# An eight-core conditioned transformer block: one PSUM sum kept open, bias rows as bf16 parts, routing in PSUM, time angle on GpSimd, and new instruction orders

## Chip, cores, metric

One Trainium2 chip, 8 cores. Each core does 2 of 16 batch elements; nothing is exchanged. The time is that of the slowest core, in device microseconds.

## The reference, cut

```python
# x: (16, 128, 128); per batch element:
x = rotate(x, theta, phi)                                  # pairs of columns
h = gelu(x @ down_W.T + down_b)                            # adapter, width 32
h = where(valid, h @ expert_W[idx].T + expert_b[idx], h) + domain_emb[idx]
x = layernorm(h @ up_W.T + up_b + x) * gamma + beta
scale, shift = split(silu(sin_emb(t)) @ W_ada + b_ada)
x = ln(x) * (1 + scale) + shift
q, k, v = x @ Wq + bq, x @ Wk + bk, x @ Wv + bv            # 16 heads of 8
probs = softmax(where(mask, -inf, q @ k.T / sqrt(8) + attention_bias))
x = x + (probs @ v) @ Wo + bo                              # z2
h = ln(x) * g2 + beta2
x = x + gelu2(h @ W1 + b1) @ W2 + b2                       # z3, width 512
h = ln(x) * ln_g + ln_b
h = instance_norm_over_tokens(h) * softplus(g_style) + b_style   # style from the subject's embedding
gates = top2(softmax(h @ router_w)), renormalised          # 8 experts
y = sum_e gates[e] * (relu(h @ exp_w1[e] + exp_b1[e]) @ exp_w2[e] + exp_b2[e])
return x + y
```

## The kernel before

Every engine runs one program written out by hand, with semaphores between them, so the order of the calls in each engine's list is the order of its work. Three stages follow one another for the two batch elements of a core, with the second element's work laid between the first one's: adapter and first norms, attention in eight steps of four heads, then feed-forward, style norm, routing and eight experts. Each expert product is taken as three bf16 products (high and low parts of weights and of activations), all eight experts are computed for every token, and the low parts of the weights are made on GpSimd, those of the hidden values on GpSimd and DVE in turn. After the attention sum (`attended`) has been closed and read for its norm, `output_start` builds the same sum again in the same PSUM region, with the row for `b2` added, so that the feed-forward products can be accumulated on it. That row and the attention row are made by the `PAIR` product and copied to SBUF by ScalarE. The lists of orders are at the end of each engine's block and are not printed here where they are long.

Of the kernel before, what the change touches and what calls it, by code (L numbers as in the profile page):

```python
# [29 lines left out]
E = 8  # L30
UNITS = NB * E
NSUB, SE, SH = 32, 64, 128
PARTS = 72
# [13 lines left out]
def table(*columns):  # L47
# [12 lines left out]
    ("hyp_b1", 1), ("hyp_b2", 1), ("sty_b1", 1), ("sty_g", 1), ("sty_b", 1), ("bv0", 2), ("head4", HG),  # L60
# [10 lines left out]
    ("sty_w2", 2 * D), ("pick", E), ("b1_rep", 128), ("b2_rep", D), ("row_pair", D), ("ones", S))  # L71
# [3 lines left out]
def build(nc, xT, bias, mask, vecs, mats, smls, experts, out):  # L75
    with ExitStack() as ctx:
# [18 lines left out]
        def sml(n, rows, j=0, w=None):  # L95
# [12 lines left out]
                                       "angles_t", "trig_t", "emb")]  # L108
        idc, valid, invalid = [sb(n, [128, NB]) for n in ("idc", "valid", "invalid")]
# [13 lines left out]
        rows_sb = sb("rows_sb", [2, D])  # L123
# [28 lines left out]
        pick = sb("pick", [PARTS, E], BF16)  # L152
# [5 lines left out]
        lead, tied, ahead = [sb(n, [128, NB, E, E]) for n in ("lead", "tied", "ahead")]  # L158
        rank, rexp = [sb(n, [128, NB, E]) for n in ("rank", "rexp")]
# [29 lines left out]

        def weight(b):  # L190
            return P[5 + b][:, 416:416 + E]

        Q, K, V = (P[3][:, 0:S], P[7][:, 0:S]), (P[4][:, 0:S], side(1)), (main(0), main(1))
        CHOSEN, EBIAS, WCOMB, ADA = P[1][0:A, 0:NB * A], P[2][0:A, 128:128 + NB], P[2][:, 0:D], P[4][:, 0:2 * NB]
        STY, PAIR, CTX_TURNED = P[7], P[7][0:2, 256:256 + D], P[4][:, 0:S]
# [13 lines left out]
        def ff_bank(b, part):  # L209
# [12 lines left out]
                             "p_picked", "p_passed")]  # L222
        p_trig, p_trig_t, p_emb, p_downs, p_down, p_turns, p_turn = [
# [59 lines left out]
        def _(pool):  # L283
# [8 lines left out]

            def identity():
                pool.wait_ge(s_early, 16)
                pool.tensor_copy(ident_bf[:, :], ident).then_inc(p_bf, 1)
# [5 lines left out]
            def biases():  # L301
# [4 lines left out]
                pool.tensor_copy(bias_f[:, 128:], sml("b2_rep", PARTS)).then_inc(p_parts, 1)  # L306
# [38 lines left out]

            constants()
            identity()
            masked()
            inverse_root(0, 0)
            inverse_root(1, 0)  # L350
            inverse_root(0, 1)
            biases()
            inverse_root(1, 1)
            weights1_low(0)
            weights1_low(1)
            weights2_low(0)
            weights1_low(2)
            weights1_low(3)
            weights1_low(4)
            inverse_root(2, 0)  # L360
            weights1_low(5)
            weights2_low(1)
            inverse_root(3, 0)
            weights1_low(6)
            weights2_low(2)
            inverse_root(4, 0)
            weights1_low(7)
            inverse_root(2, 1)
            hidden_low(0)
            weights2_low(3)  # L370
            hidden_low(2)
            inverse_root(3, 1)
            weights2_low(4)
            inverse_root(4, 1)
            hidden_low(4)
            hidden_low(6)
            weights2_low(5)
            weights2_low(6)
            weights2_low(7)
# [6 lines left out]
        def _(act):  # L386
# [12 lines left out]
            def time_sines():  # L399
                act.wait_ge(p_t, 9)  # L400
                act.activation(trig_t[:, :], angles_t[:, :], ACT.Sin).then_inc(p_trig_t, 1)
# [119 lines left out]
            queries(0, 3)  # L521
            values(0)
            exps(0)
            style_third_out()
            exps(1)
            turned_high(0)
            exps(2)
            style_values()
            turned_high(1)
            exps(3)  # L530
            turned_high(2)
            queries(1, 0)
            turned_high(3)
            style_exp()
            queries(1, 1)
            queries(1, 2)
            queries(1, 3)
            values(1)
            exps(4)
            context_turned(0)  # L540
            style_log()
            exps(5)
            tables("exp_and_others")
            turned_high(4)
            ff_in(0)
            exps(6)
            gate(0, 0)
            turned_high(5)
# [27 lines left out]
        def _(pe):  # L576
# [64 lines left out]
            def style_products():  # L641
# [3 lines left out]
                pe.matmul(PAIR, vec("bv0"), mat("Wo"), start=True, stop=False)  # L645
                pe.matmul(PAIR, mat_sb[0:2, MAT["ident"][0]:MAT["ident"][0] + 2], sml("row_pair", 2), start=False, stop=True)
# [88 lines left out]
            def attended_start(b):  # L735

                pe.wait_ge(p_style, 3)
                pe.matmul(main(b), x2T[:, b, :], ident, start=True, stop=False)
                pe.matmul(main(b), sml("ones", 1), rows_sb[0:1, :], start=False, stop=False)
# [39 lines left out]
            def ff_down(b, part):  # L779
                pe.wait_ge(s_ff, b * 2 + part + 1)  # L780
                for c in range(part * (FC // 2), (part + 1) * (FC // 2)):
                    ins = pe.matmul(main(b), ff[:, b, c, :], mat("W2", c * 128, 128), start=False, stop=(c == FC - 1))  # L782
# [65 lines left out]
            subject()  # L848
            adapter_chosen()
            adapter_bias()  # L850
            adapter_turn(0)
            adapter_down(0)
            adapter_up()
            adapter_down(1)
            adapter_out(0)
            embedding_products()
            style_first()
            adapter_turn(1)
            style_second()
            adapter_out(1)  # L860
            turn_normed(0)
            masks(0)
            masks(1)
            project_k(0)
            project_q(0)
            project_v(0)
            scores(0)
            scores(1)
            masks(2)
            style_third()  # L870
            scores(2)
            transposes(0)
            masks(3)
            style_products()
            scores(3)
            transposes(1)
            transposes(2)
            turn_normed(1)
            context(0)
            masks(4)  # L880
            masks(5)
            project_v(1)
            project_q(1)
            project_k(1)
            transposes(3)
            context(1)
            scores(4)
            context(2)
            context(3)
            scores(5)  # L890
            turn_context(0)
            masks(6)
            attended_start(0)
            masks(7)
            attended(0)
            transposes(4)
            scores(6)
            transposes(5)
            ff_bias(0)
            turn_ff(0)  # L900
            scores(7)
            ff_up(0, 0)
            ff_up(0, 1)
            output_start(0)
            transposes(6)
            ff_down(0, 0)
            ff_down(0, 1)
            context(4)
            transposes(7)
            context(5)  # L910
            ff_bias(1)
            context(6)
            turn_style(0)
            pe.wait_ge(p_idle, 1)
            pe.wait_ge(s_max, STEPS * 2)
            filler(P[0][:, :], 1)
            context(7)
# [12 lines left out]
            output_start(1)  # L930
# [3 lines left out]
            expert_down(0)  # L934
# [3 lines left out]
            expert_down(1)  # L938
            expert_up(7)
            expert_down(2)  # L940
            expert_down(3)
            router(1)
            expert_up(8)
            expert_up(9)
            expert_down(4)
            expert_up(10)
            expert_up(11)
            expert_down(5)
            expert_down(6)
            expert_up(12)  # L950
            expert_down(7)
            expert_up(13)
            expert_down(8)
            expert_down(9)
            expert_up(14)
# [9 lines left out]
        def _(dve):  # L965
# [33 lines left out]

            def time_angle(n):  # L1000

                if n > 1:
                    dve.wait_ge(p_t, n - 1)
                if n == 1:
                    dve.wait_ge(p_idf, 1)
                    ins = dve.tensor_scalar(steps_t[:, :], idf[:, NB:2 * NB], 0.01, 4000.0, ALU.mult, ALU.mult)
                elif n == 2:
                    ins = dve.tensor_scalar(angle_t[:, :], steps_t[:, :], vec("freq"), None, ALU.mult)
                elif n == 3:
                    ins = dve.scalar_tensor_tensor(turns_t[:, :], angle_t[:, :], 1.0 / TWO_PI, vec("half_turns"), ALU.mult, ALU.add)  # L1010
                elif n == 4:
                    ins = dve.tensor_scalar(whole_t[:, :], turns_t[:, :], ROUND, ROUND, ALU.add, ALU.subtract)
                elif n == 5:
                    ins = dve.scalar_tensor_tensor(left0_t[:, :], whole_t[:, :], -C1, angle_t[:, :], ALU.mult, ALU.add)
                elif n == 6:
                    ins = dve.scalar_tensor_tensor(left1_t[:, :], whole_t[:, :], -C2, left0_t[:, :], ALU.mult, ALU.add)
                elif n == 7:
                    ins = dve.scalar_tensor_tensor(left2_t[:, :], whole_t[:, :], -C3, left1_t[:, :], ALU.mult, ALU.add)
# [583 lines left out]
```

## Time and profile before

| | |
|---|---|
| median of 3 runs | 77.79 us (77.14 to 77.88) |
| the profiled execution | 77.19 us, its span 75.4 us (cores 74.2 to 75.4) |
| PE busy | 64.7 us (86%) |
| DVE, ScalarE, GpSimd busy | 53.0, 45.8, 37.1 us |
| chain that ended last | PE 73%, DVE 11%, DMA 6%, issue 4%, POOL 2% |
| PE busy from 44 to 61 us | 16.18 of 17.00 us |
| PE busy from 31 to 44 us; DVE; ScalarE | 12.57; 10.50; 9.01 of 13.00 us |
| the nine time-angle operations on DVE | 0.15 to 0.22 us each, from 4.57 to 7.23 us |
| ACT_TABLE_LOAD | 4 times, mean 1283 ns |

The span is the profiler's time from the first to the last instruction of the slowest core; the device time is somewhat longer. The chain is followed back from the last instruction. "issue" is time in which an engine waited for nothing that the profile shows. The granted clock of TensorE is near full in every slice.

### The profile page before, as it was taken

What the parts mean: (1) busy time and instruction counts of PE and PEld (TensorE: products, weight loads), DVE (VectorE), ACT (ScalarE), POOL (GpSimd) and SP (SyncE); (2) the same over time, 40 slices, a digit from 0 to 9 for tenths busy, and PEclk for the clock granted to TensorE, in tenths of its full rate; (3) what the DMA queues carried; (4) which work ended last, traced back from release to release, by engine and by line L of the source; (5) the groups of instructions that cost most, each with busy time, mean ns of one, the idle gap of its engine ahead of it and who ended that gap; (6) DMA issues with size and microseconds to landing.
All of it is one profiled execution on the core that took longest, in us unless ns stands there. A gap on an engine that the chain in (4) does not pass through costs nothing.

```text
span 75.4 us, 2042 instructions; the slowest of 8 cores (74.2 to 75.4 us)
## 1 busy us (share of the span) xinstructions
PE 64.7 (86%) x685; PEld 51.1 (68%) x685; DVE 53.0 (70%) x225; ACT 45.8 (61%) x142; POOL 37.1 (49%) x55
## 2 busy tenths in 40 slices
PE   0009999899999999999999999999999929999970
PEld 0008469474255786466895589899999829999960
DVE  4299558641696978939879877837898999633960
ACT  0611904527599798999983108897966926849000
POOL 7110403209845999029109935637599991324100
PEclk9999999999999999999999999999999999999999
DMA  0998999999999994000000000000000000010001
GB/s 14 245 148 220 267 332 346 296 361 324 353 299 319 350 356 176 0 0 0 0 9 4 0 0 0 0 9 0 0 0 9 0 0 0 4 43 0 0 0 35
DMA packets 3057, 8.52 MB, mean 113 GB/s; under 512 B 472, under 2 KB 1440, under 8 KB 2792
## 3 DMA queue, kind: packets, MB, share of 16 engines
q1 hardware_dynamic: 2820, 8.07, 34.7%
q10 hardware_dynamic: 228, 0.33, 1.7%
q8 instruction: 5, 0.08, 0.4%
q14 instruction: 4, 0.03, 0.1%
HBM read 8.27 MB, written 0.13 MB: 111 GB/s over the span
## 4 chain that ended last, share of the span: by engine, by line
PE 73%; DVE 11%; DMA 6%; issue 4%; POOL 2%; ACTq 1%; DVEq 0%
PE bank L696 11%; DMA sml_sb<-in_smls 6%; PE bank L812 5%; PE bank L813 5%; PE bank L843 5%; PE bank L845 5%; PE bank L844 5%; PE bank L814 5%; PE bank L712 4%; PE bank L689 3%; PE bank L775 3%; PE bank L782 3%; PE bank L839 2%; DVE pT_low L1200 2%; POOL rstd L328 2%
## 5 line engine op out<-in xcount | busy, mean ns | idle before, releaser
L503 ACT ACTIVATE hide<-bank,vec_sb 128x128 f32<-128x128 f32 x64 | 17.6, 382 | 6.2 <-PE bank L814 4.1
L328 POOL TENSOR_TENSOR rstd<-mv,neghalf 128x1 f32<-128x1 f32 x8 | 4.8, 598 | 18.0 <-DVE mv L1148 18.0
L344 POOL TENSOR_TENSOR hide_low<-hide 128x512 bf16<-128x512 f32 x8 | 8.7, 1100 | 8.0 <-ACT hide L503 8.0
L843 PE MATMUL bank<-w_sb,hide 128*128 128x128 bf16 x64 | 11.7, 219 | 0.0
L845 PE MATMUL bank<-w_sb,hide_low 128*128 128x128 bf16 x64 | 11.6, 219 | 0.0
L844 PE MATMUL bank<-w_low,hide 128*128 128x128 bf16 x64 | 11.6, 217 | 0.0
L813 PE MATMUL bank<-hT,w_low 128*128 128x128 bf16 x64 | 11.6, 220 | 0.0
L812 PE MATMUL bank<-hT,w_sb 128*128 128x128 bf16 x64 | 11.6, 220 | 0.0
L814 PE MATMUL bank<-hT_low,w_sb 128*128 128x128 bf16 x64 | 11.5, 217 | 0.0
L463 ACT ACTIVATE probs<-negs,negmax 128x128 f32<-128x128 f32 x32 | 10.2, 392 | 1.2 <-DVE negmax L1191 1.1
L696 PE MATMUL bank<-k_bd,q_g 128*128 128x512 f32 x16 | 10.2, 737 | 0.3 <-DVE k_bd L1177 0.2
L1191 DVE CUSTOM_DVE_ANT_0 negs<-bank,bias_sb 128x128 f32<-128x128 f32 x32 | 7.4, 286 | 2.7 <-PE bank L696 2.4
L1326 DVE SCALAR_TENSOR_TENSOR acc<-bank,gates,acc 128x128 f32<-128x128 f32 x16 | 5.5, 345 | 3.9 <-PE bank L845 3.7
L336 POOL TENSOR_TENSOR w_low<-w_sb 128x512 bf16<-128x512 f32 x8 | 8.2, 1037 | 0.0
L332 POOL TENSOR_TENSOR w_low<-w_sb 128x512 bf16<-128x512 f32 x8 | 8.2, 1038 | 0.0
L1316 DVE TENSOR_TENSOR hide_low<-hide 128x512 bf16<-128x512 f32 x8 | 6.7, 840 | 0.1
L812 PEld LDWEIGHTS bank<-hT,w_sb 128*128 128x128 bf16 x64 | 6.3, 98 | 0.1
L393 ACT ACT_TABLE_LOAD x4 | 5.1, 1283 | 1.9 <-issue 1.9
L843 PEld LDWEIGHTS bank<-w_sb,hide 128*128 128x128 bf16 x64 | 6.2, 97 | 0.0
L844 PEld LDWEIGHTS bank<-w_low,hide 128*128 128x128 bf16 x64 | 6.2, 97 | 0.0
L813 PEld LDWEIGHTS bank<-hT,w_low 128*128 128x128 bf16 x64 | 6.1, 96 | 0.0
L814 PEld LDWEIGHTS bank<-hT_low,w_sb 128*128 128x128 bf16 x64 | 6.1, 96 | 0.0
(206 smaller groups left out, 159.4 us busy)
## 6 DMA issues: line engine op xcount, KB each, us to landing
w_sb<-in_experts SPq DMA_DIRECT2D x8, 512.0 KB, 16.9
bias_sb<-in_bias SPq DMA_DIRECT2D x2, 1024.0 KB, 11.3
mat_sb<-in_mats SPq DMA_DIRECT2D x1, 516.0 KB, 16.0
mat_sb<-in_mats SPq DMA_DIRECT2D x1, 256.0 KB, 5.4
sml_sb<-in_smls SPq DMA_DIRECT2D x1, 254.2 KB
mat_sb<-in_mats ACTq DMA_DIRECT2D x1, 240.0 KB, 3.1
mat_sb<-in_mats SPq DMA_DIRECT2D x1, 192.0 KB, 5.6
mat_sb<-in_mats SPq DMA_DIRECT2D x1, 160.0 KB, 6.2
```

Source lines behind the costliest of these rows:

```text
L332: pool.tensor_tensor(w1_low[:, e, :], w_sb[:, e, 0:FF], high(w_sb[:, e, 0:FF]), ALU.subtract).then_inc(s_w1_pool, 1)
L336: pool.tensor_tensor(w2_low[:, e, :], w_sb[:, e, FF:], high(w_sb[:, e, FF:]), ALU.subtract).then_inc(s_w2_pool, 1)
L344: pool.tensor_tensor(hide_low[:, slot, :], hide[:, slot, :], high(hide[:, slot, :]), ALU.subtract).then_inc(s_hl_pool, 1)
L463: ins = act.activation(probs[:, b, h, :], negs[:, b, h, :], ACT.Exp, scale=-1.0, bias=negmax[:, b, h:h + 1])
L503: ins = act.activation(hide[:, slot, col], up_bank(n)[:, col], ACT.Relu, bias=vec("exp_b1", e * FC + c, 1))
L696: pe.matmul(score_bank(s)[:, :], q_g[:, b, g, :], k_bd[:, b, :, :].rearrange("p j k -> p (j k)"), start=False, stop=True).then_inc(s_score, 1)
L812: pe.matmul(bank[:, col], high(w_sb[:, e, col]), high(hT[:, b, :]), start=True, stop=False)
L813: pe.matmul(bank[:, col], w1_low[:, e, col], high(hT[:, b, :]), start=False, stop=False)
L814: ins = pe.matmul(bank[:, col], high(w_sb[:, e, col]), hT_low[:, b, :], start=False, stop=True)
L843: pe.matmul(down_bank(n), high(hide[:, slot, tok]), high(w2), start=False, stop=False)
L844: pe.matmul(down_bank(n), high(hide[:, slot, tok]), w2_low[:, e, col], start=False, stop=False)
L845: ins = pe.matmul(down_bank(n), hide_low[:, slot, tok], high(w2), start=False, stop=(c == FC - 1))
```

## The change

- The PSUM group of `main(b)` is not rebuilt: `output_start` is gone, the feed-forward products accumulate on the attention sum that stands there, with `skip_group_check`. `turn_ff` becomes a matmul with `is_transpose`.
- The rows `bo` and `b2` join the table of bf16 parts made on GpSimd (three parts of each row, picked by a one-hot column), and are added by one bf16 matmul each. The products `PAIR` and their copy go. The row `bv @ Wo` is replaced by adding `bv` as a bias where ScalarE copies the turned context.
- Routing: the differences of the logits and the ranks lie in PSUM, and one operand is read from the logits in PSUM.
- The time angle is computed on GpSimd (12 instructions in place of 9 on DVE).
- ScalarE loads the gelu table right after the first sines, does both adapter gelus, and loads the silu table again for the time sines and silu: five table loads in place of four. The style values, exponential and logarithm come before the first softmax.
- All engines get new orders.

```diff
 PE
             def attended_start(b):
-                pe.wait_ge(p_style, 3)
+                pe.wait_ge(p_pick, 1)
+                pe.wait_ge(p_bias, 2)
                 pe.matmul(main(b), x2T[:, b, :], ident, start=True, stop=False)
-                pe.matmul(main(b), sml("ones", 1), rows_sb[0:1, :], start=False, stop=False)
+                pe.matmul(main(b), pick[:, E + 1:E + 2].to_broadcast([PARTS, S]), bias_p[:, 128:], start=False, stop=False)
...
-            def output_start(b):
-                pe.matmul(main(b), x2T[:, b, :], ident, start=True, stop=False)
-                pe.matmul(main(b), ctxT[:, b, :], mat("Wo"), start=False, stop=False)
-                pe.matmul(main(b), sml("ones", 2), rows_sb[:, :], start=False, stop=False)
...
             def ff_down(b, part):
+                if part == 0:
+                    pe.matmul(main(b), pick[:, E:E + 1].to_broadcast([PARTS, S]), bias_p[:, 128:], start=False, stop=False, skip_group_check=True)
                 pe.wait_ge(s_ff, b * 2 + part + 1)
...
             def style_products():
-                pe.matmul(PAIR, vec("bv0"), mat("Wo"), start=True, stop=False)
-                pe.matmul(PAIR, mat_sb[0:2, MAT["ident"][0]:MAT["ident"][0] + 2], sml("row_pair", 2), start=False, stop=True)
...
             def turn_ff(b):
-                pe.transpose(side(b), nrm3[:, b, :], ident).then_inc(s_tf, 1)
+                pe.matmul(side(b), nrm3[:, b, :], ident, start=False, stop=True, is_transpose=True, skip_group_check=True
+                          ).then_inc(s_tf, 1)
 ACT
             def style_values():
-                act.activation(rows_sb[:, :], PAIR, ACT.Copy).then_inc(p_style, 1)
...
             def context_turned(b):
-                act.activation(ctxT[:, b, :], CTX_TURNED, ACT.Copy).then_inc(s_ctxT, 1)
+                act.activation(ctxT[:, b, :], CTX_TURNED, ACT.Identity, bias=vec("bv")).then_inc(s_ctxT, 1)
...
             tables("silu_and_others")
             sines()
-            time_sines()
-            subject_out()
-            time_silu()
             tables("gelu_and_others")
             adapter_hidden(0)
+            adapter_hidden(1)
+            tables("silu_and_others")
+            subject_out()
+            time_sines()
+            time_silu()
             style_first_out()
-            adapter_hidden(1)
             tables("natural_log_exp_and_others")
+            style_second_out()
+            style_third_out()
             queries(0, 0)
             queries(0, 1)
-            style_second_out()
             queries(0, 2)
+            style_values()
+            style_exp()
+            style_log()
             queries(0, 3)
-            values(0)
+            tables("exp_and_others")
             exps(0)
...
 POOL: time_angle(1..10) as on DVE before, with the products by C1, C2, C3 as instructions of their own
+            weights2_low(0)
+            weights1_low(0)
+            inverse_root(1, 1)
             biases()
...
 DVE
-                    dve.tensor_tensor(lead[:, b, :, :], logit[:, b, :].unsqueeze(1).to_broadcast([128, E, E]),
+                    dve.tensor_tensor(lead(b), lg(b).unsqueeze(1).to_broadcast([128, E, E]),
                                       logit[:, b, :].unsqueeze(2).to_broadcast([128, E, E]), ALU.subtract).then_inc(s_lead, 1)
...
             mixture_in(1)
             mixture_low(1)
-            gated_sum(2)
+            hidden_low(5)
+            gated_sum(3)
             logits(1)
             route(1, 0)
+            route(1, 1)
             logit_max(1)
-            route(1, 1)
             route(1, 2)
-            gated_sum(3)
             route(1, 3)
             route_weight(1)
+            gated_sum(4)
             route_sum(1)
             route_share(1)
             route_gates(1)
-            hidden_low(5)
-            gated_sum(4)
+            gated_sum(5)
             hidden_low(7)
```

## Rows read from the trace of the kernel before

**Rows 1.** The chain that ended last: start us, us, engine, output, line

```profile
31.86 0.41 PE bank L739 x2
...
48.38 0.22 PE bank L767 x2
48.61 0.22 PE bank L768 x2
48.83 0.41 PE bank L769 x2
```

**Rows 2.** Timeline, DVE and PE: start us, us, instruction, [idle before <- releaser]

```profile
57.23 0.96 DVE L1275 SCALAR_TENSOR_TENSOR tied<-lead,vec_sb 128x64 f32<-128x64 f32 x1
...
60.71 0.94 DVE L1316 TENSOR_TENSOR hide_low<-hide 128x512 bf16<-128x512 f32 x1
...
61.76 0.22 PE L839 MATMUL bank<-bias_p,pick 72*128 72x128 bf16 x1 [1.57 <-issue]
```

**Rows 3.** Timeline, ScalarE in the head

```profile
7.72 1.28 ACT L393 ACT_TABLE_LOAD   x1
```

More of the change, by code:

```diff
@@ L32 @@
 NSUB, SE, SH = 32, 64, 128
-PARTS = 72
+ROWS = E + 2
+PARTS = 64 + ROWS
 LN_EPS, IN_EPS = 1e-5, 1e-8
@@ L70 @@
     ("up_w", D), ("expert_b", A), ("domain_emb", A), ("ident32", A), ("subj", SE), ("hyp_w1", SH),
-    ("sty_w2", 2 * D), ("pick", E), ("b1_rep", 128), ("b2_rep", D), ("row_pair", D), ("ones", S))
+    ("sty_w2", 2 * D), ("pick", ROWS), ("b1_rep", 128), ("rows_rep", D))
 SML_LATE = SML["hyp_w1"][0]
@@ L108, in build @@
                                        "angles_t", "trig_t", "emb")]
+        turned0_t, turned1_t, turned2_t = [sb(f"turned{n}_t", [128, NB]) for n in range(3)]
         idc, valid, invalid = [sb(n, [128, NB]) for n in ("idc", "valid", "invalid")]
@@ L151, in build @@
         bias_p = sb("bias_p", [PARTS, 128 + D], BF16)
-        pick = sb("pick", [PARTS, E], BF16)
+        pick = sb("pick", [PARTS, ROWS], BF16)
         up_t, ff = [sb(n, [128, NB, FC, S]) for n in ("up_t", "ff")]
@@ L157, in build @@
         logit = sb("logit", [128, NB, E])
-        lead, tied, ahead = [sb(n, [128, NB, E, E]) for n in ("lead", "tied", "ahead")]
-        rank, rexp = [sb(n, [128, NB, E]) for n in ("rank", "rexp")]
+        tied, ahead = [sb(n, [128, NB, E, E]) for n in ("tied", "ahead")]
+        rexp = sb("rexp", [128, NB, E])
         logmax, weights, share = [sb(n, [128, NB]) for n in ("logmax", "weights", "share")]
@@ L188, in lg, with rank, lead @@
             return P[5 + b][:, 400:400 + E]
+        def rank(b):
+            return P[5 + b][:, 408:408 + E]
         def weight(b):
             return P[5 + b][:, 416:416 + E]
+        def lead(b):
+            return P[5 + b][:, 0:E * E].rearrange("p (e f) -> p e f", e=E)
         Q, K, V = (P[3][:, 0:S], P[7][:, 0:S]), (P[4][:, 0:S], side(1)), (main(0), main(1))
         CHOSEN, EBIAS, WCOMB, ADA = P[1][0:A, 0:NB * A], P[2][0:A, 128:128 + NB], P[2][:, 0:D], P[4][:, 0:2 * NB]
-        STY, PAIR, CTX_TURNED = P[7], P[7][0:2, 256:256 + D], P[4][:, 0:S]
+        STY, CTX_TURNED = P[7], P[4][:, 0:S]
         def score_bank(s):
@@ L222, in build @@
                              "p_picked", "p_passed")]
+        p_tt = sem("p_tt")
         p_trig, p_trig_t, p_emb, p_downs, p_down, p_turns, p_turn = [
@@ L291, in constants, with time_angle @@
                 pool.memset(v_high[:, :, :, HD:HD + 1], 1.0).then_inc(p_vones, 1)
+            def time_angle(n):
+                if n > 1:
+                    pool.wait_ge(p_t, n - 1)
+                if n == 1:
+                    pool.wait_ge(p_idf, 1)
+                    ins = pool.tensor_scalar(steps_t[:, :], idf[:, NB:2 * NB], 0.01, 4000.0, ALU.mult, ALU.mult)
+                elif n == 2:
+                    ins = pool.tensor_scalar(angle_t[:, :], steps_t[:, :], vec("freq"), None, ALU.mult)
+                elif n == 3:
+                    ins = pool.tensor_scalar(turns_t[:, :], angle_t[:, :], 1.0 / TWO_PI, vec("half_turns", 0, 1), ALU.mult, ALU.add)
+                elif n == 4:
+                    ins = pool.tensor_scalar(whole_t[:, :], turns_t[:, :], ROUND, ROUND, ALU.add, ALU.subtract)
+                elif n == 5:
+                    pool.tensor_scalar(turned0_t[:, :], whole_t[:, :], -C1, None, ALU.mult).then_inc(p_tt, 1)
+                    pool.tensor_scalar(turned1_t[:, :], whole_t[:, :], -C2, None, ALU.mult).then_inc(p_tt, 1)
+                    ins = pool.tensor_scalar(turned2_t[:, :], whole_t[:, :], -C3, None, ALU.mult)
+                elif n == 6:
+                    pool.wait_ge(p_tt, 1)
+                    ins = pool.tensor_tensor(left0_t[:, :], turned0_t[:, :], angle_t[:, :], ALU.add)
+                elif n == 7:
+                    pool.wait_ge(p_tt, 2)
+                    ins = pool.tensor_tensor(left1_t[:, :], turned1_t[:, :], left0_t[:, :], ALU.add)
+                elif n == 8:
+                    ins = pool.tensor_tensor(left2_t[:, :], turned2_t[:, :], left1_t[:, :], ALU.add)
+                elif n == 9:
+                    ins = pool.tensor_scalar(left3_t[:, :], left2_t[:, :], vec("half", 0, 1), PI_LO, ALU.add, ALU.min)
+                else:
+                    ins = pool.tensor_scalar(angles_t[:, :], left3_t[:, :], -PI_LO, None, ALU.max)
+                ins.then_inc(p_t, 1)
             def identity():
@@ L305, in biases @@
                 pool.tensor_scalar(bias_f[:, 0:128], sml("b1_rep", PARTS), 0.5, None, ALU.mult).then_inc(p_parts, 1)
-                pool.tensor_copy(bias_f[:, 128:], sml("b2_rep", PARTS)).then_inc(p_parts, 1)
+                pool.tensor_copy(bias_f[:, 128:], sml("rows_rep", PARTS)).then_inc(p_parts, 1)
                 pool.wait_ge(p_parts, 2)
@@ L344, in hidden_low @@
                 pool.tensor_tensor(hide_low[:, slot, :], hide[:, slot, :], high(hide[:, slot, :]), ALU.subtract).then_inc(s_hl_pool, 1)
+            time_angle(1)
             constants()
+            time_angle(2)
+            time_angle(3)
+            time_angle(4)
+            time_angle(5)
+            time_angle(6)
+            time_angle(7)
+            time_angle(8)
+            masked()
+            time_angle(9)
+            inverse_root(0, 0)
             identity()
-            masked()
-            inverse_root(0, 0)
+            time_angle(10)
             inverse_root(1, 0)
             inverse_root(0, 1)
+            weights2_low(0)
+            weights1_low(0)
+            inverse_root(1, 1)
             biases()
-            inverse_root(1, 1)
-            weights1_low(0)
+            weights2_low(1)
             weights1_low(1)
-            weights2_low(0)
+            weights2_low(2)
             weights1_low(2)
+            weights2_low(3)
             weights1_low(3)
+            weights2_low(4)
             weights1_low(4)
+            weights2_low(5)
             inverse_root(2, 0)
+            weights2_low(6)
             weights1_low(5)
-            weights2_low(1)
+            weights1_low(6)
+            weights2_low(7)
             inverse_root(3, 0)
-            weights1_low(6)
-            weights2_low(2)
+            weights1_low(7)
             inverse_root(4, 0)
-            weights1_low(7)
             inverse_root(2, 1)
             hidden_low(0)
-            weights2_low(3)
             hidden_low(2)
             inverse_root(3, 1)
-            weights2_low(4)
+            hidden_low(4)
             inverse_root(4, 1)
-            hidden_low(4)
             hidden_low(6)
-            weights2_low(5)
-            weights2_low(6)
-            weights2_low(7)
             hidden_low(8)
@@ L399, in time_sines @@
             def time_sines():
-                act.wait_ge(p_t, 9)
+                act.wait_ge(p_t, 10)
                 act.activation(trig_t[:, :], angles_t[:, :], ACT.Sin).then_inc(p_trig_t, 1)
@@ L508, in _ @@
             sines()
-            time_sines()
-            subject_out()
-            time_silu()
             tables("gelu_and_others")
             adapter_hidden(0)
+            adapter_hidden(1)
[3 more added lines that the diff above has]
+            time_silu()
             style_first_out()
-            adapter_hidden(1)
             tables("natural_log_exp_and_others")
+            style_second_out()
+            style_third_out()
             queries(0, 0)
             queries(0, 1)
-            style_second_out()
             queries(0, 2)
+            style_values()
+            style_exp()
+            style_log()
             queries(0, 3)
-            values(0)
+            tables("exp_and_others")
             exps(0)
-            style_third_out()
             exps(1)
             turned_high(0)
+            values(0)
             exps(2)
-            style_values()
             turned_high(1)
+            queries(1, 0)
             exps(3)
             turned_high(2)
-            queries(1, 0)
+            queries(1, 1)
             turned_high(3)
-            style_exp()
-            queries(1, 1)
             queries(1, 2)
+            exps(4)
+            exps(5)
+            context_turned(0)
             queries(1, 3)
+            exps(6)
+            turned_high(4)
             values(1)
[L539 to L544, printed above, removed]
             ff_in(0)
-            exps(6)
+            turned_high(5)
             gate(0, 0)
-            turned_high(5)
             gate(0, 1)
@@ L671, in project_q @@
                 if b == 1:
-                    pe.wait_ge(p_style, 3)
+                    pe.wait_ge(p_style, 2)
                 pe.matmul(Q[b], mat("Wq"), x2T[:, b, :], start=True, stop=True).then_inc(s_q, 1)
@@ L846, in expert_down @@
                 ins.then_inc(s_ed, 1)
-            subject()
             adapter_chosen()
             adapter_bias()
+            adapter_down(0)
             adapter_turn(0)
-            adapter_down(0)
             adapter_up()
@@ L855, in _ @@
             adapter_out(0)
+            adapter_turn(1)
+            subject()
+            adapter_out(1)
+            style_first()
             embedding_products()
-            style_first()
-            adapter_turn(1)
             style_second()
-            adapter_out(1)
             turn_normed(0)
             masks(0)
+            style_third()
+            project_q(0)
+            project_k(0)
+            style_products()
             masks(1)
-            project_k(0)
-            project_q(0)
-            project_v(0)
             scores(0)
             scores(1)
+            turn_normed(1)
             masks(2)
-            style_third()
+            masks(3)
             scores(2)
             transposes(0)
-            masks(3)
-            style_products()
+            project_v(0)
+            project_v(1)
+            project_k(1)
+            transposes(1)
             scores(3)
-            transposes(1)
+            masks(4)
+            project_q(1)
+            masks(5)
             transposes(2)
-            turn_normed(1)
+            scores(4)
             context(0)
[L880 to L884, printed above, removed]
             transposes(3)
             context(1)
-            scores(4)
+            scores(5)
+            masks(6)
             context(2)
             context(3)
-            scores(5)
+            scores(6)
             turn_context(0)
-            masks(6)
             attended_start(0)
+            attended(0)
             masks(7)
-            attended(0)
             transposes(4)
-            scores(6)
             transposes(5)
+            scores(7)
+            turn_ff(0)
             ff_bias(0)
-            turn_ff(0)
-            scores(7)
             ff_up(0, 0)
             ff_up(0, 1)
-            output_start(0)
             transposes(6)
@@ L907, in _ @@
             ff_down(0, 1)
+            transposes(7)
             context(4)
-            transposes(7)
             context(5)
             ff_bias(1)
-            context(6)
-            turn_style(0)
             pe.wait_ge(p_idle, 1)
@@ L916, in _ @@
             filler(P[0][:, :], 1)
+            turn_style(0)
+            context(6)
             context(7)
@@ L929, in _ @@
             ff_up(1, 1)
-            output_start(1)
+            expert_down(0)
             expert_up(4)
@@ L933, in _ @@
             ff_down(1, 1)
-            expert_down(0)
+            expert_down(1)
             expert_up(5)
@@ L941, in _ @@
             expert_down(3)
+            expert_down(4)
             router(1)
@@ L944, in _ @@
             expert_up(9)
-            expert_down(4)
+            expert_down(5)
             expert_up(10)
             expert_up(11)
-            expert_down(5)
             expert_down(6)
@@ L951, in _ @@
             expert_down(7)
+            expert_down(8)
             expert_up(13)
-            expert_down(8)
+            expert_up(14)
             expert_down(9)
-            expert_up(14)
             expert_up(15)
@@ L998, in angle @@
                 ins.then_inc(p_a, 1)
[L1000 to L1018, printed above, removed]
-                elif n == 8:
-                    ins = dve.tensor_tensor(left3_t[:, :], left2_t[:, :], vec("half"), ALU.add)
-                else:
-                    ins = dve.tensor_scalar(angles_t[:, :], left3_t[:, :], PI_LO, -PI_LO, ALU.min, ALU.max)
-                ins.then_inc(p_t, 1)
             def one_of_subjects():
@@ L1116, in style_gain @@
             def style_gain():
-                dve.wait_ge(p_style, 3)
+                dve.wait_ge(p_style, 2)
                 dve.wait_ge(p_soft, 3)
@@ L1251, in mixture_in @@
                 dve.wait_ge(s_h3c, b + 1)
-                dve.wait_ge(p_style, 3)
+                dve.wait_ge(p_style, 2)
                 dve.tensor_scalar(hT[:, b, :], main(b), rstd[:, 4, b:b + 1], style_b[:, b:b + 1], ALU.mult, ALU.add).then_inc(s_hT, 1)
@@ L1274, in route @@
                     dve.wait_ge(s_lead, b + 1)
-                    dve.scalar_tensor_tensor(tied[:, b, :, :], lead[:, b, :, :], 0.0, vec("before").rearrange("p (e f) -> p e f", e=E),
+                    dve.scalar_tensor_tensor(tied[:, b, :, :], lead(b), 0.0, vec("before").rearrange("p (e f) -> p e f", e=E),
                                              ALU.is_ge, ALU.mult).then_inc(s_tied, 1)
@@ L1278, in route @@
                     dve.wait_ge(s_tied, b + 1)
-                    dve.scalar_tensor_tensor(ahead[:, b, :, :], lead[:, b, :, :], 0.0, tied[:, b, :, :], ALU.is_gt, ALU.max
+                    dve.scalar_tensor_tensor(ahead[:, b, :, :], lead(b), 0.0, tied[:, b, :, :], ALU.is_gt, ALU.max
                                              ).then_inc(s_ahead, 1)
@@ L1282, in route @@
                     dve.wait_ge(s_ahead, b + 1)
-                    dve.tensor_reduce(rank[:, b, :], ahead[:, b, :, :], AX.X, ALU.add).then_inc(s_rank, 1)
+                    dve.tensor_reduce(rank(b), ahead[:, b, :, :], AX.X, ALU.add).then_inc(s_rank, 1)
             def route_weight(b):
@@ L1287, in route_weight @@
                 dve.wait_ge(s_rexp, b + 1)
-                dve.scalar_tensor_tensor(weight(b), rank[:, b, :], 2.0, rexp[:, b, :], ALU.is_lt, ALU.mult).then_inc(s_weight, 1)
+                dve.scalar_tensor_tensor(weight(b), rank(b), 2.0, rexp[:, b, :], ALU.is_lt, ALU.mult).then_inc(s_weight, 1)
             def route_sum(b):
@@ L1329, in _ @@
             constants()
+            identities()
             angle(1)
-            identities()
+            clamped()
             angle(2)
-            clamped()
+            validity()
+            chosen_fours()
             angle(3)
-            one_of_subjects()
-            chosen_fours()
-            angle(4)
-            validity()
-            angle(5)
-            time_angle(1)
-            valid_fours()
-            angle(6)
-            time_angle(2)
-            angle(7)
-            adapter_picked()
-            time_angle(3)
-            chosen_expert()
-            time_angle(4)
-            valid_expert()
+            valid_fours()
+            angle(4)
+            adapter_picked()
+            angle(5)
+            angle(6)
+            invalidity()
+            angle(7)
+            chosen_expert()
+            valid_expert()
+            down_swapped(0)
+            one_of_subjects()
+            down_turned(0)
             turn_swapped(0)
-            time_angle(5)
-            down_swapped(0)
-            time_angle(6)
+            down_swapped(1)
             turn_matrix(0)
-            time_angle(7)
-            down_turned(0)
-            time_angle(8)
-            invalidity()
-            time_angle(9)
+            turn_swapped(1)
             adapter_row()
-            down_swapped(1)
             adapter_passed()
+            adapter_sum()
+            turn_matrix(1)
             down_turned(1)
-            turn_swapped(1)
-            adapter_sum()
             adapter_weights()
-            turn_matrix(1)
             stats(0, 0)
@@ L1370, in _ @@
             centred(0)
-            modulation(0)
             scaled(0)
@@ L1375, in _ @@
             small_scales()
-            modulation(1)
             normed(1, 0)
             stats(0, 1)
+            moments(0, 1)
+            modulation(0)
+            centred(1)
+            modulation(1)
             modulated(0)
+            scaled(1)
             keys(0)
-            moments(0, 1)
-            centred(1)
-            maxima(0)
-            scaled(1)
-            maxima(1)
-            values_low(0)
             stats(1, 1)
-            maxima(2)
             moments(1, 1)
             normed(1, 1)
+            maxima(0)
+            maxima(1)
+            modulated(1)
+            maxima(2)
             turned_low(0)
+            keys(1)
             maxima(3)
-            modulated(1)
+            values_low(0)
             turned_low(1)
-            keys(1)
+            maxima(4)
             turned_low(2)
             turned_low(3)
-            maxima(4)
+            maxima(5)
             context_sums(0)
+            style_gain()
             context_scaled(0)
-            maxima(5)
+            maxima(6)
             stats(2, 0)
-            style_gain()
             moments(2, 0)
             normed(2, 0)
-            values_low(1)
-            maxima(6)
-            turned_low(4)
             maxima(7)
             style_scales()
+            turned_low(4)
             ff_gated(0, 0)
+            values_low(1)
             ff_gated(0, 1)
@@ L1421, in _ @@
             moments(4, 0)
+            style_mean(0)
+            context_sums(1)
             deviation(0)
-            context_sums(1)
-            style_mean(0)
+            style_offset(0)
             context_scaled(1)
-            style_offset(0)
             style_centred(0)
@@ L1431, in _ @@
             stats(2, 1)
+            route(0, 0)
             moments(2, 1)
-            route(0, 0)
-            logit_max(0)
             route(0, 1)
             route(0, 2)
+            logit_max(0)
             normed(2, 1)
@@ L1444, in _ @@
             ff_gated_whole(1)
+            gated_sum(0)
             stats(3, 1)
             moments(3, 1)
+            residual(1)
             hidden_low(3)
-            residual(1)
             normed(3, 1)
-            gated_sum(0)
+            gated_sum(1)
             stats(4, 1)
@@ L1471, in _ @@
             route_gates(1)
-            hidden_low(5)
-            gated_sum(4)
+            gated_sum(5)
             hidden_low(7)
-            gated_sum(5)
+            gated_sum(6)
             hidden_low(9)
             hidden_low(11)
-            gated_sum(6)
             gated_sum(7)
             gated_sum(8)
+            hidden_low(13)
             gated_sum(9)
             gated_sum(10)
-            hidden_low(13)
             gated_sum(11)
+            hidden_low(15)
             gated_sum(12)
-            hidden_low(15)
             gated_sum(13)
@@ L1544 @@
         "sty_g": col(g["L3_cond_sty_b2"][:D]), "sty_b": col(g["L3_cond_sty_b2"][D:]),
-        "bv0": _np.stack([g["L2_cond_bv"], _np.zeros(D, f32)], axis=1),
+        "bv": col(g["L2_cond_bv"]),
         "head4": (p[:, None] // HD % HG == _np.arange(HG)[None, :]).astype(f32),
@@ L1568 @@
         "hyp_w1": g["L3_cond_hyp_w1"], "sty_w2": g["L3_cond_sty_w2"],
-        "pick": thrice(_np.eye(E, dtype=f32)), "b1_rep": thrice(g["L2_cond_b1"].reshape(FC, 128)), "b2_rep": thrice(g["L3_cond_exp_b2"]),
-        "row_pair": _np.stack([g["L2_cond_bo"], g["L2_cond_b2"]]), "ones": _np.ones((2, S), f32),
+        "pick": thrice(_np.eye(ROWS, dtype=f32)), "b1_rep": thrice(g["L2_cond_b1"].reshape(FC, 128)),
+        "rows_rep": thrice(_np.concatenate([g["L3_cond_exp_b2"], g["L2_cond_b2"].reshape(1, D), g["L2_cond_bo"].reshape(1, D)])),
     }
```

9 lines of the change are left out of this document (3 added, 6 removed).

## The prediction

> From about 44 us to 73 us this kernel is bound by TensorE: the chain of waits is almost only matmuls there, back to back, broken by one hole. Time taken off TensorE in that stretch comes off the end directly; before it, work hops between PE, DVE and ScalarE and less comes through.
>
> What leaves TensorE: for each batch element the second opening of the output sum, 0.22 + 0.22 + 0.41 = 0.85 us, and the float32 row product of 0.41 us, against two bf16 bias products of about 0.06 us each [rows 1]. That is 1.14 us each. The second element's share lies in the bound stretch and counts in full; the first element's lies in the mixed stretch, as do the pair product's 0.5 us, and I count 0.7 us for both together.
>
> The hole: TensorE stood 1.57 us before the bias product of an expert's down projection, just until the DVE had made that hidden remainder at 60.71 to 61.65, which sat behind the whole routing of the second element, with 0.96 us for one small comparison alone [rows 2]. The new order puts this remainder ahead of the routing, and the comparisons read PSUM. I count 1.2 us, since the gates come later than they could and something else may end the wait.
>
> The head: the gelu table load ended at 9.00 us, where the adapter's first gelu began [rows 3], and nine small time-angle operations leave the DVE ahead of the adapter sum. Against this stands a fifth table load of 1.28 us, and the modulation now waits for sine and silu behind it. The first scores also get the style work ahead of them on ScalarE. Net 0.5 us.
>
> Sum: 1.14 + 0.7 + 1.2 + 0.5 = 3.5 us, from 77.8 to 74.3 us.
>
> The strongest way to the other side: the silu reload with the style values, exponential, logarithm and exp table in front of the first softmax delays attention by about 2 us, and GpSimd's remainders, moved earlier, slow the DVE's attention work by 2 us more, so that the end comes at 78.6 us.
>
> I predict 74.3 us, 72.8 to 76.3; chances 0.88 faster by over 1%, 0.07 within 1%, 0.05 slower.

## The result, and the profile after

The changed kernel takes 79.66 us (78.59 to 80.23) against 77.79 us (77.14 to 77.88): ratio 1.0177, 95% interval 1.0104 to 1.0251. It is slower, where 74.3 us was forecast. Times are medians over all runs, while ratios and intervals are taken from the fast runs alone (for the changed kernel 78.59 and 79.51 us, without 79.81 and 80.23 us). The profiled execution took 78.59 us, its span is 76.8 us. The page of the changed kernel, from its first part:

```profile
span 76.8 us, 2017 instructions; the slowest of 8 cores (75.3 to 76.8 us)
PE 62.0 (81%) x669; PEld 49.3 (64%) x669; DVE 50.9 (66%) x216; ACT 47.4 (62%) x142; POOL 40.1 (52%) x67
PE   0005699169999999998975986999999999999970
```

PE works 2.7 us less than the 64.7 us of before and the span is still 1.4 us longer. The slice with a 1 (about 13.4 to 15.4 us) is a hole in the head that the kernel before does not have. The rows that end such waits, in the waits of PE in the changed kernel (engine, line, released by: us in total, times, longest):

```profile
PE bank L678 <- DMA sml_sb<-in_smls: 2.2, 1, 2.2
PE bank L640 <- DMA sml_sb<-in_smls: 1.1, 1, 1.1
```

In its timeline for PE (start us, us, instruction, [idle before <- releaser]) the long wait stands in front of the first style product, and the work behind it in PE's order, the embedding product and the turn of the normed input, stands behind it:

```profile
12.95 0.79 PE L673 MATMUL bank<-wcomb,hid 33*128 33x128 f32 x2
15.93 0.59 PE L678 MATMUL bank<-sty,sml_sb 64*128 64x2 f32 x2 [2.19 <-DMA sml_sb<-in_smls]
16.45 1.01 PE L703 MATMUL bank<-emb,mat_sb 128*128 128x2 f32 x4
17.32 0.57 PE L683 MATMUL bank<-sty,mat_sb 128*128 128x2 f32 x2
17.75 0.45 PE L708 MATMUL bank<-mat_sb,nrm 128*128 128x128 f32 x1
```

`turn_normed(0)` (L708) reads a tile that DVE began at 14.95 us; it ran at 17.75 us. In the kernel before the same turn ran at 14.15 us.

Where the time went, by three marks in the timelines of all eight cores (medians over the cores, us). The first mark is the start of the first attention scores, the second the first expert product with a low weight part, the third the start of the last gated sum.

| kernel | first scores | first expert product | last gated sum | scores to expert | expert to last |
|---|---|---|---|---|---|
| before | 16.95 | 43.98 | 72.81 | 26.84 | 28.82 |
| changed | 20.84 | 47.48 | 73.70 | 26.58 | 26.22 |

The head lost 3.9 us and the expert stage gained 2.6 us. The 0.3 us between the attention stages is no more than the kernel before shows by itself: with its table padded to 80 rows it takes 26.59 us there.

From the changed kernel's timeline of DVE, the rows that answer to [rows 2]: the comparison takes 0.22 us, and the hidden remainder of the fifth down product (60.24 us) stands ahead of the routing. No wait in front of a down product is left in the waits of PE.

```profile
60.24 0.68 DVE L1334 TENSOR_TENSOR hide_low<-hide 128x512 bf16<-128x512 f32 x1
61.55 0.22 DVE L1293 SCALAR_TENSOR_TENSOR tied<-bank,vec_sb 128x64 f32<-128x64 f32 x1
61.81 0.22 DVE L1297 SCALAR_TENSOR_TENSOR ahead<-bank,tied 128x64 f32<-128x64 f32 x1
```

Two lines of the change are not in the diff as it is printed above: `ROWS = E + 2` and `PARTS = 64 + ROWS`. The table of small matrices, which is loaded in two transfers, has 74 rows in place of 72. The packets of the two transfers can be told by their sizes in the packed trace (1,152 bytes a row for the early part; 3,616 before and 2,600 after for the late part). From first to last packet, and the largest number of packets under way at once, over the eight cores:

```
                      early part                  late part
before,  72 rows      0.99 to 2.07 us, 7 to 12    2.55 to 3.59 us, 11 to 13
changed, 74 rows      2.81 to 3.86 us, 3 to 4     6.25 to 6.98 us, 4
```

Fewer bytes in the late part take about twice as long, and at most 4 of its packets run at a time. Theory A says that this is the loss. Its rival, theory B, blames the new order of the head, with the style work and a second silu table load in front of attention.

### The profile page after: what moved, and what is told of

It is laid out like the page before. It is cut to its first block and busy times, and to the rows that moved or that the text cites. A ratio compares the mean times of both kernels' runs of the same rounds, so it can differ in the third digit from the quotient of the medians.

```text
span 76.8 us, 2017 instructions; the slowest of 8 cores (75.3 to 76.8 us)
## 1 busy us (share of the span) xinstructions
PE 62.0 (81%) x669; PEld 49.3 (64%) x669; DVE 50.9 (66%) x216; ACT 47.4 (62%) x142; POOL 40.1 (52%) x67
```

## Experiments

### The changed kernel with 80 rows

```diff
-PARTS = 64 + ROWS
+PARTS = 80
```

> The changed kernel with its table of small matrices padded from 74 rows to 80 (six rows of zeros); nothing else differs. Theory A, the two loads of this table land late because their 74 rows are spread over few DMA engines: the early part lands before 6.5 us and the late part before 13 us (8.3 and 15.9 us in the changed kernel), TensorE no longer waits about 1 us at the expert bias product and 2 to 3 us at the first style product, the first scores start near 17.7 us in place of 21.0, and the kernel takes about 76.3 us, 1.5 to 3% less than the kernel before. Theory B, the new order of the head (style work and the second silu table load in front of attention) is what costs: the first scores stay after 20 us and the kernel stays above 78.5 us.

Measured: 76.14 us (76.12 to 76.15); the kernel before, run beside it, 77.86 us; ratio 0.983, interval 0.9745 to 0.9914. The waits of PE on its slowest core name no DMA any more, and its timeline has the style product without a wait:

```profile
11.82 0.79 PE L673 MATMUL bank<-wcomb,hid 33*128 33x128 f32 x2
12.24 0.56 PE L678 MATMUL bank<-sty,sml_sb 64*128 64x2 f32 x2
13.24 0.98 PE L703 MATMUL bank<-emb,mat_sb 128*128 128x2 f32 x4 [0.45 <-ACT emb L454]
```

The early part takes 0.83 to 2.04 us from first to last packet with 9 to 14 under way, the late part 1.86 to 2.66 us with 11 to 13. The first scores start at 17.77 us (median of the cores). Six rows of zeros take about 3 us off the changed kernel: 3.5 us by the medians of all runs (79.66 to 76.14), 2.9 us without the two longest runs of the changed kernel (79.05 to 76.14), and the first scores start 3.1 us earlier. Theory A expected this, and theory B's 78.5 us is excluded.

### The kernel before with 74 rows

```diff
-PARTS = 72
+PARTS = 74
```

> The kernel before with the table of small matrices padded from 72 to 74 rows of which the last two are zeros; every order and every other instruction as before. Theory A: the early part of the table, which the first matmul needs, lands about 2 us later and the late part about 4 us later, so the head grows by 2 to 3.5 us and the kernel takes 80 to 81.3 us. Theory B: no change, within 0.5 us of 77.8 us.

Measured: 83.65 us, against 77.86 us; ratio 1.0788, interval 1.0683 to 1.0893. Two rows of zeros alone cost the old order 5.8 us, more than the 2 to 3.5 us that theory A expected. The timeline of PE on its slowest core shows where:

```profile
7.61 0.37 PE L586 MATMUL bank<-onehot_s,sml_sb 32*64 32x2 f32 x2 [7.61 <-DMA sml_sb<-in_smls]
12.51 1.01 PE L656 MATMUL bank<-emb,mat_sb 128*128 128x2 f32 x4
18.39 0.58 PE L629 MATMUL bank<-sty,sml_sb 64*128 64x2 f32 x2 [4.88 <-DMA sml_sb<-in_smls]
```

The late part has 3,616 bytes a row here, and takes 8.2 to 9.2 us with 3 or 4 packets at once; the old order puts the first style product ahead of the second element's adapter, so PE stands 4.9 us. The mechanism is theory A's; the size was taken from the smaller table of the changed kernel.

### The kernel before with 80 rows

```diff
-PARTS = 72
+PARTS = 80
```

> The kernel before with the table of small matrices padded from 72 to 80 rows. Theory A: the rows are spread over more engines than 74 and at least as many as 72, so the time is that of the kernel before within 0.5 us; it shows that more rows as such cost nothing. If the number of rows or bytes was what made the loads late, it is slower than with 74 rows, above 80 us. Theory B: no change either.

Measured: 77.49 us, against 77.86 us; ratio 0.9964, interval 0.9909 to 1.002. The number of rows and of bytes is not what costs: 80 rows are as good as 72. The late part takes 2.2 to 3.0 us with 13 to 17 packets at once.

### The style chain behind the first scores, 74 rows kept

```diff
 ACT
             time_silu()
-            style_first_out()
             tables("natural_log_exp_and_others")
-            style_second_out()
-            style_third_out()
             queries(0, 0)
             queries(0, 1)
             queries(0, 2)
+            queries(0, 3)
+            style_first_out()
+            exps(0)
+            style_second_out()
+            exps(1)
+            turned_high(0)
+            style_third_out()
+            values(0)
+            exps(2)
             style_values()
             style_exp()
             style_log()
-            queries(0, 3)
             tables("exp_and_others")
-            exps(0)
-            exps(1)
-            turned_high(0)
-            values(0)
-            exps(2)
             turned_high(1)
 PE: style_first, style_second, style_third and style_products behind scores(0), scores(1), scores(2) and transposes(0)
```

> The changed kernel with 74 rows kept, but the style chain (three style products, their copies, style values, exponential and logarithm, and the last table load) moved on TensorE and ScalarE from in front of the first scores to behind them; the embedding products come first. Theory A: the late landing still stands, but nothing in the head waits for the late part any more; the 1 us wait for the early part stays, the first scores start near 18.8 us in place of 21.0, and the kernel takes about 77.5 us. Theory B: the whole head loss goes, the first scores start before 17.5 us and the kernel takes under 76.3 us.

Measured: 83.12 us, against 77.86 us; ratio 1.0615, interval 1.0402 to 1.0827. The first scores came at 18.05 us, between theory A's 18.8 and theory B's 17.5 us. As theory A says, no matmul waits for the late part and the wait for the early part stays (0.8 us on the slowest core). The total missed both expectations: from the first scores to the first expert product this kernel takes 32.4 us in place of 26.6. The timeline of ScalarE shows the style values, exponential, logarithm and table load in the midst of the softmax, and that of PE the waits they made:

```profile
28.83 0.21 ACT L486 ACTIVATE soft<-soft 128x2 f32<-128x2 f32 x1
29.07 0.20 ACT L490 ACTIVATE soft<-soft 128x2 f32<-128x2 f32 x1
29.29 1.28 ACT L442 ACT_TABLE_LOAD   x1
30.59 0.60 ACT L517 ACTIVATE pT_high<-bank 128x512 bf16<-128x512 f32 x1
```

```profile
PE bank L743 <- ACT q_g L497: 1.3, 1, 1.3
PE bank L695 <- ACT sty L475: 0.9, 1, 0.9
```

These two waits are 2.2 of the 5.8 us. Between those two marks on core 0, TensorE is busy 26.8 of 32.2 us, against 23.6 of 26.4 us in the changed kernel: 3.2 us more at work, the moved style products among it, and 2.6 us more idle. As a test between the theories it says only that no time is lost in the head by the late part when nothing there needs it. This other order also put a table load into the softmax, so its 83.12 us does not tell what the style work costs in front of attention.

### 80 rows, with time angle and table order of the kernel before

```diff
 ACT
             sines()
+            time_sines()
+            time_silu()
             tables("gelu_and_others")
             adapter_hidden(0)
             adapter_hidden(1)
-            tables("silu_and_others")
             subject_out()
-            time_sines()
-            time_silu()
             style_first_out()
 POOL: the time angle gone; DVE: its nine operations back, between the others of the head, of which two change place
 PE: embedding_products() ahead of style_first()
```

> The changed kernel with 80 rows, and in it the time angle back on DVE (nine operations between the others of the head), the time sines and silu before the gelu table on ScalarE as in the kernel before (four table loads), and the embedding products ahead of the first style product. Everything else stays as changed. With 80 rows alone the first scores started at 18.37 us and the kernel took 76.14 us. Theory H1, the fifth table load and the GpSimd chain hold up the modulation: the query product starts about 0.6 us earlier than 15.90 us, the first scores before 17.8 us, and the kernel takes about 75.5 us. Theory H2, the style products between the query product and the first scores, and the adapter's own chain, set the head: the first scores stay within 0.3 us of 18.37 us or come later because DVE has nine operations more ahead of the adapter's sum, and the kernel takes 76.0 to 76.8 us.

Measured: 76.90 us, against 77.97 us; ratio to the kernel before 0.9918, interval 0.9877 to 0.996. The first scores start at 19.05 us (median), against 17.77 us with 80 rows alone. H1 falls. H2's direction holds, though 76.90 us is just above its range. Three things were changed at once, and the run does not part them. One of them shows in the trace: on ScalarE's timeline of the slowest core the time sines come at 8.54 us, the gelu table load then ends at 10.28 us, and the first adapter gelu follows it at 10.29 us, in place of 8.06 us with the time angle on GpSimd.

```profile
8.54 0.20 ACT L409 ACTIVATE trig_t<-angles_t 128x2 f32<-128x2 f32 x1 [1.96 <-DVE angles_t L1023]
9.00 1.28 ACT L401 ACT_TABLE_LOAD   x1
10.29 0.36 ACT L422 ACTIVATE hid<-bank,vec_sb 32x128 f32<-32x128 f32 x1
```

## Why the forecast was wrong

The main cause of the measured outcome is the row count of one small table. The change adds the rows of `bo` and `b2` to it, so it has 74 rows in place of 72. The same changed kernel with the table padded to 80 rows took 76.14 us in place of 79.66 us; the kernel before, with nothing altered but 74 rows in place of 72, took 83.65 us in place of 77.86 us, and with 80 rows 77.49 us. With 72 or 80 rows the packets of the table's late load run 11 to 17 at a time and are through in 1.9 to 3.6 us; with 74 rows at most 4 run at a time, and it takes 6.2 to 9.2 us. In the changed kernel TensorE waited 2.2 us for that load, until its first style product ran at 15.9 us, and in TensorE's order the modulation and all of attention stood behind it; the table's early load had cost it 1.1 us before. The Trainium skill, page "DMA: Bandwidth & Descriptors", section "Why a DMA increments its semaphore by 16 and not by 1", says that a DMA is split over the largest number of engines up to 16 that divides its slowest dimension: an estimate from that rule is 12 engines for 72 rows, 2 for 74 and 16 for 80. The packets under way at once (7 to 13, 3 to 4, 8 to 17) rank in that way, and so do the times of the late load at equal bytes a row (2.6 to 3.6, 8.2 to 9.2, 2.2 to 3.0 us); that the split itself is by divisors was tried at these three counts only.

- The step that failed: the head was put at a net gain of 0.5 us, from the gelu table loaded early and the time angle gone from DVE, against one more table load. The first scores came 3.9 us later (16.95 to 20.84 us, medians of the cores). Of this 3.1 us is the 74 rows (17.77 us with 80). The size of the loaded table is part of the change, and no term of the sum spoke of it.
- The rest of that step missed too: with 80 rows the first scores are still 0.8 us later than before, not 0.5 us earlier. Medians of the cores tell where. The first adapter gelu starts 1.9 us earlier (9.40 to 7.46 us) and DVE's result of the first norm 0.5 us earlier (12.12 to 11.59 us), as much as the net gain that was counted. But the first modulation value, now behind the silu reload and the time sines, comes 2.2 us later (11.77 to 13.97 us), so that the first projection starts when it did (15.29 and 15.30 us). The new order then takes the query before the key: the key product starts 0.6 us later (15.29 to 15.86 us), and DVE lays out the keys behind it (to 17.29 us, before to 16.80 us). From there to the first scores it is 0.5 us, where a style product and a mask product stand, against 0.15 us before. With the style products moved behind the scores that distance is 0.15 us again (17.90 to 18.05 us). Read so, about 0.5 us of the 0.8 us is the exchange of query and key, and 0.3 us the style product; the exchange was not tried alone. The slowest core before and with 80 rows:

```profile
15.27 0.71 PE L666 MATMUL bank<-x2T,mat_sb 128*128 128x128 f32 x2
16.92 3.69 PE L696 MATMUL bank<-k_bd,q_g 128*128 128x512 f32 x4
```

```profile
16.46 0.63 PE L713 MATMUL bank<-x2T,mat_sb 128*128 128x128 f32 x2
17.03 1.01 PE L695 MATMUL bank<-sty,sml_sb 64*128 64x2 f32 x4
17.14 0.75 DVE L1195 SCALAR_TENSOR_TENSOR k_bd<-bank,vec_sb 128x512 f32<-128x512 f32 x1 [1.11 <-PE bank L713]
18.37 3.62 PE L743 MATMUL bank<-k_bd,q_g 128*128 128x512 f32 x4
```

- Together, the new places of time angle and table loads are still worth having: with the time angle back on DVE, four table loads, the embedding products ahead of the style products and the rest as changed with 80 rows, the first scores came 1.3 us later again and the kernel took 76.90 us in place of 76.14 us.
- The bound stretch, right in its sum and partly by luck: 1.14 us for the second element's matmuls and 1.2 us for a hole of 1.57 us in front of an expert's down product, 2.34 us in all, were forecast. From the first expert product to the last gated sum the kernels before take 28.82 us with 72, 74 or 80 rows, and all with the new order 26.22 to 26.23 us: 2.6 us. The matmuls were put too high: the second building of the sum gave 0.96 us back (48.22 to 49.18 us), the bias product in its place takes 0.28 us until the next one starts and not 0.06 us, and the float32 row product of 0.41 us ran at 43.0 us, before the first expert product. That is 0.7 us. The hole was put too low: it went whole, 1.57 us. The other 0.3 us or so of the 2.6 us was not followed.
- Of the hole, the first reason is borne out by the order of the rows: the hidden remainder now stands ahead of the routing. The second, that comparisons are cured by an operand in PSUM, cannot be read from the comparison itself. It took 0.96 us beside a GpSimd remainder of the weights and 0.22 us for the first element, beside a GpSimd operation on one element a partition; in the changed kernel, whose remainders were moved earlier, it takes 0.22 us with no remainder beside it. But the next routing operation, the one that picks weights by rank, meets a GpSimd remainder in both kernels. Its rank operand lay in SBUF before and lies in PSUM now, and it takes 0.86 us before and 0.17 us after, on all eight cores. How much of the closed hole is the order and how much PSUM was not parted.

```profile
46.31 1.04 POOL L344 TENSOR_TENSOR hide_low<-hide 128x512 bf16<-128x512 f32 x1 [0.76 <-ACT hide L503]
46.52 0.86 DVE L1288 SCALAR_TENSOR_TENSOR bank<-rank,rexp 128x8 f32<-128x8 f32 x1 [0.40 <-ACT rexp L493]
```

```profile
50.24 1.04 POOL L383 TENSOR_TENSOR hide_low<-hide 128x512 bf16<-128x512 f32 x1 [0.75 <-ACT hide L551]
50.45 0.17 DVE L1306 SCALAR_TENSOR_TENSOR bank<-bank,rexp 128x8 f32<-128x8 f32 x1 [0.38 <-ACT rexp L541]
```

- The mixed stretch, too hopeful: 0.7 us was counted for 1.6 us of matmuls taken out before the expert stage. From the first scores to the first expert product the changed kernel takes 26.58 us, with 80 rows 26.96 us; the kernel before takes 26.84 us, with 80 rows 26.59 us. No gain stands out from that scatter. With 80 rows TensorE waits there 1.0 us for one low part of the turned probabilities and 0.7 us for the scaled context, both from DVE, where the kernel before has no such wait:

```profile
PE bank L759 <- DVE pT_low L1218: 1.0, 1, 1.0
PE bank L780 <- DVE ctxv L1227: 0.7, 2, 0.5
```

- The other side named in the forecast (silu reload and style work in front of the softmax 2 us, DVE slowed by GpSimd in attention 2 us more) was not the way it came. Of the head's 3.9 us all but 0.8 us goes with the row count, and the attention stage is no longer than before.

The sum as measured: with the head at -3.9 us, the stretch up to the experts at most +0.3 us and the expert stretch at +2.6 us, the last gated sum starts 0.9 us later by the medians of the cores. Without the 74 rows the change is a gain of 1.7% (0.983, interval 0.9745 to 0.9914), less than half of the 3.5 us that was forecast.

## What to carry to other kernels

When a change adds rows to a loaded tensor, look at the row count as a cost of its own: 72 and 80 rows were alike, and 74 cost about 3 us in one order of work and 5.8 us in another, with no instruction added. Pad the table to a row count that spreads well, and read in the waits of the bound engine what the first use of each load stood for. A change in many parts is best read by marks at the stage borders over all cores: here the medians of the expert stretch came out within 0.02 us in every kernel of one order, so that loss and gain could be kept apart. A sum that comes out near the forecast can still hold two terms that are wrong in opposite ways, so read each term by itself.

## What the runs showed of the hardware

- Two rows more in a load of about 250 KB made it land some 6 us later (8.2 to 9.2 us from its first to its last packet, against 2.6 to 3.6 us), though the packets themselves took about as long each (209 to 254 ns in the mean against 197 to 244 ns): only fewer ran at once. A load of 128 rows issued just before, on the same queue (1,280 bytes a row), took 1.8 to 2.9 us from first to last packet. A later load on that queue, of 128 rows of 4,128 bytes, took 7.7 to 10.3 us in the three kernels with 74 rows, and 2.7 to 5.0 us in the four with 72 or 80 rows, so the cost does not end with the table's own load.
- DVE operations with both inputs in SBUF took longer beside a GpSimd operation that reads 512 elements a partition: 0.96 us for 64 elements a partition, against 0.22 us beside a GpSimd operation on one element, and 0.86 us for 8 elements a partition. The latter, with one input moved to PSUM, took 0.17 us beside the same kind of GpSimd operation. The row of 0.22 us, from the first element in the kernel before:

```profile
45.06 0.22 DVE L1275 SCALAR_TENSOR_TENSOR tied<-lead,vec_sb 128x64 f32<-128x64 f32 x1
```
